# The front of a selective scan: another order of loads, projections and filler matmuls

### What does this kernel compute?

```python
h = _rmsnorm(x, norm_w)
xz = h @ in_proj_w.T
xc, z = jnp.split(xz, 2, axis=-1)
xc = conv(xc, conv_w, causal, 4 taps) + conv_b      # 256x256 matrix per tap
xc = _silu(xc)
A = -jnp.exp(A_log)
dBC = xc @ x_proj_w.T
delta, Bm, Cm = dBC[..., :64], dBC[..., 64:80], dBC[..., 80:]
delta = _softplus(delta @ dt_proj_w.T + dt_proj_b)
deltaA = jnp.exp(delta[..., None] * A)
BX = (delta * xc)[..., None] * Bm[:, :, None, :]
_, hs = associative_scan(aL * aR, aR * xL + xR)     # along the sequence, 16 states
y = einsum("blhn,bln->blh", hs, Cm) + D * xc
out = y * _silu(z) @ out_proj_w.T
return x + out
```

### What does the change do?

The load of the first projection's weights is cut in halves: the columns of XC come where the whole came, those of Z after the small projections' weights, together with the second phase's `W_in`, which moves ahead of `A_log`, `D`, `keep` and the biases. The convolution waits for its weights alone; its bias now counts on the semaphore of the small projections. TensorE's program begins with 15 filler matmuls in place of 10, with 4 more after the transposes and 3 after the first projection. It runs all taps of the convolution in one piece, then the transposes of half 1, the small projections, XC of half 1, and Z of half 0 last, into another bank; ScalarE takes Z within the scan. The split of the biases moves from VectorE to GpSimd. VectorE squares both halves of `W_in` first, then adds dt's bias, then splits B and C. ScalarE's exponential of `A_log` moves behind the SiLU and the copies.

```diff
--- before.py
+++ after.py
@@ -115,17 +115,17 @@
         sp.dma_start(self.whole[E:E + 1, 0], w["proj_b"].unsqueeze(0)).then_inc(self.loaded, 16)
         sp.dma_start(self.whole[E + 1:E + 2, 0, 0:E], w["router_b"].unsqueeze(0)).then_inc(self.loaded, 16)
 
-    def take_parts(self, dve):
+    def take_parts(self, pool):
 
         nc, whole, split, step = self.nc, self.whole, self.split, self.step
-        dve.wait_ge(self.loaded, 48)
-        nc.vector.tensor_copy(split[:, 0], whole[:, 0]).then_inc(step, 1)
-        dve.wait_ge(step, 1)
-        nc.vector.tensor_tensor(whole[:, 1], whole[:, 0], split[:, 0], ALU.subtract).then_inc(step, 1)
-        dve.wait_ge(step, 2)
-        nc.vector.tensor_copy(split[:, 1], whole[:, 1]).then_inc(step, 1)
-        dve.wait_ge(step, 3)
-        nc.vector.tensor_tensor(split[:, 2], whole[:, 1], split[:, 1], ALU.subtract).then_inc(step, 1)
+        pool.wait_ge(self.loaded, 48)
+        nc.gpsimd.tensor_copy(split[:, 0], whole[:, 0]).then_inc(step, 1)
+        pool.wait_ge(step, 1)
+        nc.gpsimd.tensor_tensor(whole[:, 1], whole[:, 0], split[:, 0], ALU.subtract).then_inc(step, 1)
+        pool.wait_ge(step, 2)
+        nc.gpsimd.tensor_copy(split[:, 1], whole[:, 1]).then_inc(step, 1)
+        pool.wait_ge(step, 3)
+        nc.gpsimd.tensor_tensor(split[:, 2], whole[:, 1], split[:, 1], ALU.subtract).then_inc(step, 1)
 
     def place(self, sp):
 
@@ -198,7 +198,7 @@
         self.up_short = sb("up_short", [P, 2], BF16)
         self.up = sb("up", [P, 2])
         self.up_all = sb("up_all", [P, 2])
-        self.s_ssd = sem("whole_w_in_loaded")
+        self.s_ssd = sem("z_and_ssd_weights_loaded")
         self.s_const = sem("constants_ready")
         self.s_sq = sem("squares_ready")
         self.s_ssq = sem("ssd_squares_ready")
@@ -208,10 +208,12 @@
         self.s_hi = sem("hi_ready")
         self.s_low = sem("ssd_low_ready")
 
-    def load(self, sp):
-        EB = self.weights.EB
+    def load_ssd(self, sp):
         for k in range(KD):
             sp.dma_start(self.ssd.whole[:, k], self.ssd.w["W_in"][k * P:(k + 1) * P, :]).then_inc(self.s_ssd, 16)
+
+    def load_experts(self, sp):
+        EB = self.weights.EB
         for j in range(self.NJ):
             for k in range(KD):
                 sp.dma_start(self.whole[:, j, k], self.weights.w["expert_w"].rearrange(
@@ -230,7 +232,7 @@
 
     def square_ssd(self, dve, k):
 
-        dve.wait_ge(self.s_ssd, 16 * KD)
+        dve.wait_ge(self.s_ssd, 16 * (KD + 1))
         at = self.NJ + k
         self.nc.vector.scalar_tensor_tensor(self.ssd.parts[:, k, 0], self.ssd.whole[:, k], 1.0, self.ssd.whole[:, k], ALU.mult,
                                             ALU.mult, accum_out=self.squares[:, at:at + 1]).then_inc(self.s_ssq, 1)
@@ -708,7 +710,7 @@
     NCQ = 4
 
     HT, XC, CV, Z, DBC, DT = range(6)
-    WARM_UP = 10
+    WARM_UP = 15
     with ExitStack() as ctx:
         def sb(name, shape, dt=F32):
             return ctx.enter_context(nc.sbuf_tensor("m_" + name, shape, dt))
@@ -831,11 +833,11 @@
         bias.whole = g[0:bias.E + 2]
 
 
-        front_banks = ({HT: front[0][:], XC: front[1][:], CV: front[0][:], Z: yps[:].rearrange("p k t -> p (k t)"),
+        front_banks = ({HT: front[0][:], XC: front[1][:], CV: front[0][:], Z: spare[:],
                         DBC: front[0][:], DT: front[1][:]},
                        {HT: Bps[:, 1].rearrange("p i t -> p (i t)"), XC: mix_bank[:],
                         CV: turn_bank[:], Z: front[1][:], DBC: front[0][:], DT: front[1][:]})
-        order = [(0, HT), (0, XC), (1, HT), (0, CV), (0, DBC), (0, Z), (0, DT), (1, XC), (1, CV), (1, Z), (1, DBC), (1, DT)]
+        order = [(0, HT), (0, XC), (0, CV), (1, HT), (0, DBC), (0, DT), (1, XC), (0, Z), (1, CV), (1, Z), (1, DBC), (1, DT)]
 
         def bank_of(h, use):
             return front_banks[h][use]
@@ -856,18 +858,21 @@
                 sp.dma_start(dst[:], src.rearrange("(k p) n -> p k n", p=P)).then_inc(sem, 16)
 
             column(norm_w, w["norm_w"], s_wn)
-            rows(w_in, w["in_proj_w"], s_wi)
+            halves = w["in_proj_w"].rearrange("(k p) n -> p k n", p=P)
+            sp.dma_start(w_in[:, :, 0:D], halves[:, :, 0:D]).then_inc(s_wi, 16)
             sp.dma_start(w_conv[:], w["conv_w"].rearrange("j (k p) n -> p j k n", p=P)).then_inc(s_wc, 16)
             sp.dma_start(x_res[:, TB:NT, :], xv[:, TB:NT]).then_inc(s_x[1], 16)
-            column(conv_b, w["conv_b"], s_wc)
+            column(conv_b, w["conv_b"], s_wd)
             rows(w_xp, w["x_proj_w"], s_wd)
             sp.dma_start(w_dt[:], w["dt_proj_w"]).then_inc(s_wd, 16)
             column(dt_b, w["dt_proj_b"], s_wd)
+            sp.dma_start(w_in[:, :, D:], halves[:, :, D:]).then_inc(split.s_ssd, 16)
+            split.load_ssd(sp)
             rows(a_log, w["A_log"], s_wa)
             column(d_skip, w["D"], s_wa)
             sp.dma_start(keep[:], keep_dram.partition_broadcast(P)).then_inc(s_keep, 16)
             bias.load(sp)
-            split.load(sp)
+            split.load_experts(sp)
 
             def store_C(h):
                 sp.wait_ge(s_dlow, h + 1)
@@ -945,6 +950,7 @@
             residual(1)
             skip_diagonals()
             ffn.constants(pool)
+            bias.take_parts(pool)
             for n in range(NS):
                 read_out(0, n)
                 if n == 5:
@@ -987,7 +993,7 @@
 
                     pe.wait_ge(s_spin, 1)
                 if h == 0:
-                    pe.wait_ge(s_wi, 16)
+                    pe.wait_ge(*(s_wi, 16) if use == XC else (split.s_ssd, 16 * (KD + 1)))
                 for k in range(KD):
                     mm = nc.tensor.matmul(bank_of(h, use)[:, m * TH:(m + 1) * TH],
                                           w_in[:, k, (col + m) * P:(col + m + 1) * P], hT_of[h][:, k, :],
@@ -1001,7 +1007,7 @@
                 pe.wait_ge(s_hT, KD * (h + 1))
                 if h == 0 and m == 0 and j == 0:
                     pe.wait_ge(s_pad, 1)
-                    pe.wait_ge(s_wc, 32)
+                    pe.wait_ge(s_wc, 16)
                 for k in range(KD):
                     mm = nc.tensor.matmul(bank_of(h, CV)[:, m * TH:(m + 1) * TH], w_conv[:, j, k, m * P:(m + 1) * P],
                                           xc[:, k, h * TH + j:h * TH + j + TH], start=(j == 0 and k == 0),
@@ -1015,7 +1021,7 @@
 
                     pe.wait_ge(split.s_step, 2)
                 if h == 0:
-                    pe.wait_ge(s_wd, 48)
+                    pe.wait_ge(s_wd, 64)
                 for k in range(KD):
                     mm = nc.tensor.matmul(bank_of(h, DBC)[0:R + 2 * NS, 0:TH], w_xp[:, k, :], xs[:, h, k, :],
                                           start=(k == 0), stop=(k == KD - 1))
@@ -1052,7 +1058,7 @@
                 pe.wait_ge(s_hc, step + 1)
                 if n == 0:
 
-                    pe.wait_ge(*(s_g, 1) if h else (s_sz, 1))
+                    wait_if(pe, s_g, h)
                 nc.tensor.matmul(yps[:].rearrange("p k t -> p (k t)"), ident[:],
                                  hc[:, step % NHC].rearrange("p k t -> p (k t)"), start=(n == 0),
                                  stop=(n == NS - 1)).then_inc(s_hcu, 1)
@@ -1103,17 +1109,18 @@
 
             keep_busy(nc, turn_bank[:, 0:P], ident, WARM_UP)
             transposes(0)
+            keep_busy(nc, turn_bank[:, 0:P], ident, 4)
             in_proj(0, XC, 0, 0)
             in_proj(0, XC, 0, 1)
-            convs(0, 0, 4)
+            keep_busy(nc, turn_bank[:, 0:P], ident, 3)
+            convs(0, 0, 8)
             transposes(1)
-            convs(0, 4, 8)
-            in_proj(0, Z, KD, 0)
             x_proj(0)
-            in_proj(0, Z, KD, 1)
             dt_proj(0)
             in_proj(1, XC, 0, 0)
             in_proj(1, XC, 0, 1)
+            in_proj(0, Z, KD, 0)
+            in_proj(0, Z, KD, 1)
             pe.wait_ge(s_sel, 1)
             broadcast_B(0)
             broadcast_B(1)
@@ -1232,20 +1239,19 @@
             nc.scalar.activation(sel[:], bc_last(sel_one[:], P), ACT.Copy).then_inc(s_sel, 1)
             take_hT(0)
             take_xc()
+            primer.load(act, ACT.Silu)
+            act.wait_ge(s_wd, 64)
+            take_conv(0)
+            take_dlow(0)
+            take_hT(1)
+            primer.load(act, ACT.Exp)
             act.wait_ge(s_wa, 32)
             nc.scalar.activation(a_exp[:], a_log[:], ACT.Exp).then_inc(s_ae, 1)
-            take_hT(1)
-            primer.load(act, ACT.Silu)
-            act.wait_ge(s_wc, 32)
-            take_conv(0)
-            take_dlow(0)
-            take_z(0)
-            primer.load(act, ACT.Exp)
             softplus(0)
             primer.load(act, ACT.Exp)
             act.wait_ge(s_a, 1)
             pieces = {0: lambda: split.square(act, 0), 1: lambda: split.square(act, 1), 2: lambda: split.square(act, 2),
-                      3: lambda: split.square(act, 3), 4: lambda: (take_conv(1), take_z(1)), 7: lambda: take_dlow(1),
```

(14 more changed lines are left out.)

### What does the profiler show before the change?

The page is one execution under the profiler, slowest core; times in us unless marked ns, Lnnn a source line. Parts: engine busy times, 40 slices in busy tenths (PEclk is TensorE's granted clock), DMA queues, the critical chain, the costliest instruction groups (busy, mean ns, idle before and its releaser), DMA issues. The chain is left out here.

```text
span 236.1 us, 3614 instructions; the slowest of 8 cores (232.8 to 236.1 us)
## 1 busy us (share of the span) xinstructions
PE 195.4 (83%) x1222; PEld 128.0 (54%) x1222; DVE 178.8 (76%) x413; ACT 115.8 (49%) x217; POOL 90.3 (38%) x134
## 2 busy tenths in 40 slices
PE   7489999875558397799898997879888999998981
PEld 6368776432213153434257654754777998964640
DVE  1249489999999989999889874847999756476442
ACT  8113599996359740762123453439852224424240
POOL 6234007754635443646529451302069400102111
PEclk9759999999965769999999999999999999999998
DMA  4849647302200120200000000000012121000000
GB/s 112 248 123 294 200 188 203 104 10 83 64 25 25 64 92 1 71 17 0 0 3 0 0 1 0 4 0 0 3 14 27 15 23 21 3 0 0 3 22 22
DMA packets 18588, 12.31 MB, mean 52 GB/s; under 512 B 11910, under 2 KB 17034, under 8 KB 18570
## 3 DMA queue, kind: packets, MB, share of 16 engines
q1 hardware_dynamic: 18570, 12.08, 18.2%
HBM read 11.25 MB, written 0.29 MB: 49 GB/s over the span
## 5 line engine op out<-in xcount | busy, mean ns | idle before, releaser
L931 POOL TENSOR_TENSOR shared_region<-shared_region,m_c_sb 128x512 f32<-128x512 f32 x31 | 39.3, 1267 | 17.4 <-DVE shared_region L1378 17.4
L1056 PE MATMUL m_yps<-shared_region,ident 128*128 128x512 f32 x64 | 37.6, 674 | 3.9 <-DVE m_g L1388 3.5
L1227 ACT ACTIVATE shared_region<-m_delta,m_a_neg 128x256 f32<-128x256 f32 x64 | 27.5, 496 | 9.4 <-DVE shared_region L1378 6.9
L1056 PEld LDWEIGHTS m_yps<-shared_region,ident 128*128 128x128 f32 x64 | 13.7, 218 | 8.4 <-issue 5.0
L1046 PE MATMUL m_Bps<-m_bc,m_sel 96*128 96x512 bf16 x22 | 9.3, 428 | 9.5 <-DVE shared_region L1378 9.5
L674 DVE SCALAR_TENSOR_TENSOR f_acc<-f_s,f_gate,f_acc 128x256 f32<-128x256 f32 x30 | 15.0, 500 | 2.5 <-ACT f_s L543 1.5
L543 ACT ACTIVATE f_s<-m_front,scale_back 128x512 f32<-128x512 f32 x12 | 8.2, 687 | 17.0 <-PE m_front L494 17.0
L1378 DVE TENSOR_TENSOR_SCAN shared_region<-shared_region,m_carry,m_Bps 128x256 f32<-128x256 f32 x22 | 15.8, 740 | 0.9
L1367 DVE TENSOR_TENSOR m_Bps<-m_u,m_Bps 128x512 f32<-128x512 f32 x22 | 14.9, 676 | 0.0
L1378 DVE TENSOR_TENSOR_SCAN shared_region<-shared_region,m_Bps 128x256 f32<-128x256 f32 x22 | 14.1, 673 | 0.8
L927 POOL COPY m_carry<-shared_region 128x2 f32<-128x2 f32 x16 | 3.0, 185 | 30.2 <-DVE shared_region L1378 30.2
(11 more groups left out here) (405 smaller groups left out, 506.3 us busy)
## 6 DMA issues: line engine op xcount, KB each, us to landing
m_c_sb<-m_c_rows SPq DMA_DIRECT2D x8, 512.0 KB, 3.8
split_whole<-in_L_ffn_expert_w SPq DMA_DIRECT2D x8, 256.0 KB, 8.0
s_w_in<-in_L_attn_b_W_in SPq DMA_DIRECT2D x2, 656.0 KB, 7.6
m_w_conv<-in_L_attn_a_conv_w SPq DMA_DIRECT2D x1, 1024.0 KB, 9.2
x_res<-in_L_attn_a_x SPq DMA_DIRECT2D x2, 256.0 KB, 7.5
m_w_in<-in_L_attn_a_in_proj_w SPq DMA_DIRECT2D x1, 512.0 KB, 6.6
s_w_out<-in_L_attn_b_W_out SPq DMA_DIRECT2D x1, 512.0 KB, 7.2
shared_region<-s_y SPq DMA_DIRECT2D x32, 16.0 KB, 1.9
```

Of the source, the lines that this page charges most:

```text
L931: nc.gpsimd.tensor_tensor(hc[:, step % NHC], hs[:, step % NHS], bc_mid(c_sb[:, quad % 2, n % NCQ, :], KD), ALU.mult).then_inc(s_hc, 1)
L1056: nc.tensor.matmul(yps[:].rearrange("p k t -> p (k t)"), ident[:], hc[:, step % NHC].rearrange("p k t -> p (k t)"), start=(n == 0), stop=( ...
L1227: ins = nc.scalar.activation(dA[:, step % NDA, m, :], delta[:, h, m, :], ACT.Exp, scale=a_neg[:, m, n:n + 1])
```

### How long did it take before?

| what | before |
|---|---|
| median of 3 runs | 240.09 us (239.27 to 241.12) |
| the profiled execution, its own time | 238.19 us |
| its span on the slowest core (core 2) | 236.1 us |
| spans of the 8 cores | 232.8 to 236.1 us |
| TensorE busy | 195.4 us (83%) |
| VectorE busy | 178.8 us (76%) |
| ScalarE busy | 115.8 us (49%) |
| GpSimd busy | 90.3 us (38%) |
| mean granted TensorE clock, slowest core | 0.937 |

### Faster or slower?

The kernel now needs 1.0% less time.

The changed kernel takes 237.35 us (median of 4 runs, 236.91 to 238.11) against 240.24 us (4 runs) of the kernel before: a ratio of 0.9896, 95% interval 0.9863 to 0.9930. Timed again beside the experiments, it took 0.9940 of the kernel before (0.9896 to 0.9984; 237.34 us beside 239.25 us). The ratios use only executions in the chip's faster state, so they differ a little from the ratios of the medians.

What follows compares the result with a forecast made beforehand. The prediction took a serial chain, first projection to first scan step, as the bound, at half clock on the slowest core. Savings of 1.8, 2.3, 0.4 and 0.4 us made about 4.9, 4.1 net: 236.0 us, range 233.0 to 239.5.

Steps and rivals of the forecast that it cites:

- The longer warm-up and the fillers hold the clock: Front, TensorE: full clock instead of half takes 1.8 us off the first projection and 2.3 us off the convolution.
- The convolution began when the projection was ready, not when a weight landed: Start of the convolution: its first records waited for the copied projection, not for a weight load; no size of its own.
- fillers that do not raise the clock: Rival at the front: fillers queue about 1 us ahead of real work, weights land late; 242.5 us, no separate chance given.
- The transposes inside the convolution cost 0.4 us: TensorE's convolution: the second half's transposes no longer stand inside it, which saves 0.4 us.
- z ahead of the small projections costs 0.4 us: TensorE after the convolution: the z projection no longer stands ahead of the small projections, which saves 0.4 us.
- this split: Bias split moved to GpSimd, before its first read-out: counted among small additions off the path, with no time given.
- If the weights land late, up to 2 us of the gain go: VectorE's squares ahead of the step size's bias: about 2 us lost if weights land as before; expected near 19 to 20.
- The shift should reach the end: From the scan's start on: VectorE is nearly always busy, so the earlier start, about 4.9 us, should reach the end.

### Why was the prediction right, and where a term was wrong?

The prediction said 236.0 us (233.0 to 239.5) and a gain of 4.1 us; measured were 237.35 us and a gain of 2.9. Timed again, the changed kernel took 237.34 us beside 239.25 us, a ratio of 0.9940. The direction and the mechanism at the front held. Two terms were too large: the clock's, which was read on the slowest core, and the share of the gain that reaches the end. Part of the first figure is luck: in the traces the cores ended only 1.6 us earlier on average (mean span 234.8 to 233.2 us), and 1.5 us in the repeated timing.

**Main cause of the gain.** The first scan instruction starts 2.9 us earlier on average over the cores (33.01 to 30.07 us), because the convolution starts 1.2 us earlier (13.49 to 12.26) and takes 1.8 us less up to the SiLU (9.05 to 7.26 us). Of these 1.8 us, 1.3 are the clock (the first sixteen records of the convolution took 4.96 us on average, 5.4 to 6.2 on five cores, and take 3.70 now), and 0.5 the transposes of the other half, which no longer stand inside it. From there the chain to the first scan is no shorter (10.5 us in both), and the scan phase is not shorter either, so VectorE carries the shift on. No part gave a time clear of noise: the fillers alone gave 1.0021 of the time, the order alone 0.9974, fillers with the bias no longer waited for 1.0002. The whole gave 0.9896 and, repeated, 0.9940 (0.9896 to 0.9984). That last interval overlaps with that of the order alone (0.9936 to 1.0012); what sets the two apart is the first scan, at 29.87 against 30.90 us. The other moves of the change (Z, VectorE's order, the split of the biases) were not tried one by one.

**"The longer warm-up and the fillers hold the clock": right, and the term too large.** The first projection takes 1.99 us on all eight cores where it had taken 3.1 to 3.8 on six. But the 1.8 us for the projection and 2.3 us for the convolution were read on the slowest core; the mean over the cores is 1.2 us (3.17 to 1.99) and 1.3 us. The Trainium skill, "TensorE: Matmul & The Clock Gate", Part 1, says that the throttled state is the default and that activity releases it; the traces of the front agree, with half clock after TensorE's idle times in the kernel before, and a granted clock of 1.00 on every core from 8 to 20 us where fillers stand in them.

**"The convolution began when the projection was ready, not when a weight landed": true of one core, and taken for all.** It was read on the slowest core. On four of the other seven the load of the bias came last, by up to 2.4 us of waiting, as here on core 4 of the kernel before:

```profile
13.29 5.38 PE L1006 MATMUL m_front<-m_xc,m_w_conv 128*128 128x256 f32 x16 [2.40 <-DMA m_conv_b<-in_L_attn_a_conv_b]
```

Half-clock projection and bias both ended near 13.5 us and hid each other: with the fillers alone the convolution still started at 13.47 us, with the new order of loads and work alone at 13.32, with the whole change at 12.26. The prediction's rival, fillers that do not raise the clock, did not name this wait either.

**"The transposes inside the convolution cost 0.4 us": right for the kernel before (0.5 us), and more once the convolution comes earlier.** The other half's rows come no earlier then. With fillers added and the bias no longer waited for, but the transposes left in place, TensorE waited 1.13 us for them and lost about 1.6 us from the end of the convolution's first half to the start of its second (17.04 to 18.66 us on one core). The start of the convolution was 0.9 us ahead of the kernel with the fillers alone, the SiLU only 0.2 us (21.64 against 21.81 us).

**"z ahead of the small projections costs 0.4 us": right in kind, and partly given back.** From SiLU to the bias of the step size it took 4.18 us on every core before, and 3.63 us on six cores now. But from that bias to the first scan it took 6.29 us on every core before and 6.4 to 6.8 now, 0.3 us more on average. The profile shows part of it: where GpSimd does the split of the biases at the same time, which was moved there, VectorE's minimum on the softplus input takes up to 0.84 instead of 0.43 us (0.74 on core 1). The prediction put this split at nothing.

**"If the weights land late, up to 2 us of the gain go": right in kind.** The second phase's weights landed early enough on six cores. On two, the squares began at 20.95 and 21.17 us and held back the step size by 1.4 and 1.1 us, 0.3 us on the mean of eight cores.

**"The shift should reach the end": this is the term that failed.** From first scan to the second phase's states it held (145.4 us before and after). The stretch behind it, up to VectorE's last combine in the second phase, grew from 27.4 to 28.7 us; in further executions it took 27.4 and 27.7 us before and 29.2 after. Of the growth, 0.9 us lies in 16 small stores, which are issued one after another and for which TensorE waits, and 0.5 us behind them, where TensorE came back at half clock. The fillers' additional instructions moved a load of queue q8 from 197 us or later, after the stores, to about 190 us, among them; the store issued then took 2.20 us on core 1 instead of 0.6. With the same filler columns in as few instructions as before, the load was back behind the stores, the front was as fast (29.95 us), and the kernel took 236.41 us, 0.9801 of before (0.9740 to 0.9862). In that comparison the kernel before was slower than in the others (240.64 us); beside the changed kernel's 237.35 us the step is 0.9 us. This load is not the whole reason: from VectorE's last operand to ScalarE's read of the stored data it took 12.6 to 12.8 us before, 13.5 to 13.7 in the changed kernel, and 13.3 with the load put back. The rest, too, lies in the issues: with that load put back, the first load of q8 among the stores met one of queue q14 within 0.2 us on seven of eight cores, and the store issued then took 1.4 to 2.0 us. Why they meet is open. The Trainium skill, "Runtime: NRT & Kernel Launch", Instruction fetch mechanics, says that an engine's code is fetched in blocks over a DMA queue of its own while it runs, and that a crossing is "mostly hidden". Here the queue of stores shows it: 114 of the 115 late stores that took over 1 us to issue had such a load at their side.

**The late clock.** After a longer wait for the stores (2.58 us against 0.42 on the same core) TensorE came back at half clock: on 4 and 6 of 8 cores in two executions, on 1, 1 and 2 before. Filler matmuls in that wait, 6 and 9 of them, brought it to 1 and to 0 cores, and the part of the stretch behind the stores back from 9.1 and 9.4 us to 8.6 and 8.7. The times, 236.51 and 237.64 us beside 237.34 us, do not settle what that is worth.

**Eight cores.** The time goes by the slowest core. In the repeated timing the mean span of the cores fell from 235.2 to 233.7 us and that of the slowest from 237.1 to 235.9. The slowest stays some 2 us behind the mean, and it is another core from one execution to the next; with 9 late fillers two cores lost 3 us each between first scan and states, the others at most 0.5.

### What carries over to other kernels?

When a wait ends last, look on every core for what would have ended next: here a half-clock matmul, a 1 KB bias and a transpose in the wrong place stood behind one another, and mending one or two of them gave no time clear of noise. Filler matmuls are better wide than many: ten wide ones held the first projection at 1.99 us on all eight cores as the 22 narrow ones did, without moving the later code loads. A gain at the front has to be followed to the last queue that waits on small stores.

### What did the runs show of the hardware?

- A changed number of TensorE instructions in the first 12 us changed what happens at 190 us: with 24 or more matmul records added, each core of six executions had two loads of the instruction queue q8 among the late stores; with the old number, each core of five had one. That q8 carries TensorE's code is taken from this.
- A load of code can hold up the issue of a store. In eleven executions the median of 1408 late stores took 0.61 us to issue. Of the 202 with a load of q8 or q14 starting within 0.3 us of their own start, 91 took over 1 us, of the other 1206 only 24.
- The granted clock in the records is not always what the durations say. On core 7 of the kernel before, the projection took 3.78 us, as at half clock, while the window reads 1.00:

```profile
9.70:14.20 4.50, 3.80 (x9) 1.00 0.84 176
```

  The Trainium skill, "TensorE: Matmul & The Clock Gate", Seeing it yourself, says of the clock gate's trace events that they have been "observed to be unreliable"; this row agrees. The durations are the surer guide.
- A 1 KB column load can be the last to land: the convolution's bias was waited for 2.0 and 2.4 us on two cores of the kernel before, where 1 MB of weights, issued ahead of it, counted on the same semaphore. On core 0 it landed 9.3 us after its issue. With the bias no longer waited for, the weights themselves were waited for, by 1.68 us on one core.
- VectorE's square of the second phase's weights takes 1.53 us the first time and 1.93 us the second on the changed kernel's core 1, where GpSimd works beside the second; before, both took 1.5.
